# Turning the rounded gate and up weights by transposing transfers instead of TensorE

### What does this kernel compute?

```python
def _quant_weight(w):
    scale = jnp.mean(jnp.abs(w)) + EPS
    wq = jnp.clip(jnp.round(w / scale), -1.0, 1.0)
    return (wq, scale)
...
def _qlinear(x, w):
    wq, ws = _quant_weight(w)
    xq, xs = _quant_act(x)
    y = jnp.einsum('bsi,oi->bso', xq, wq)
    return y * xs * ws
gate = jax.nn.silu(_qlinear(x, w_gate))
up = _qlinear(x, w_up)
return _qlinear(gate * up, w_down)
```

### What was edited?

The sixteen transposes of a piece on TensorE and the copy from PSUM on VectorE are gone. VectorE now clips a piece on both sides in its buffer, the second time in place, and SyncE turns it with one transposing transfer from SBUF to SBUF (512 KB). A buffer is free for piece n + 2 once the transfer of piece n has landed. The turned weights are laid out by piece, (4, 16, 128), instead of (2048), and the feed-forward stage reads a moving operand of four blocks of 128. The transfers stand at fixed places among SyncE's stores and loads, and TensorE waits for all eight before the pipeline starts.

```diff
@@ block.sync
+                def turn(n):
+                    sp.wait_ge(s_q, n + 1)
+                    sp.dma_start(P["gT" if n < 4 else "uT"][:, n % 4, :, :], qb[n % 2], transpose=True).then_inc(s_t[n % 2], 16)
+
                 store_parts(0, 0)
+                turn(0)
                 store_parts(0, 1)
                 load_keys(0, 0)
                 load_queries(0, 0)
+                turn(1)
                 store_parts(0, 2)
                 load_queries(0, 1)
+                for n in (2, 3, 4):
+                    turn(n)
                 store_parts(0, 3)
+                turn(5)
                 sp.wait_ge(s_x1, 32)
                 load_x(1)
                 load_queries(0, 2)
+                turn(6)
                 load_shifts(0, 0)
+                turn(7)
                 store_parts(0, 4)
                 batches(sp, step)
@@ block.tensor
-                def piece(n):
-                    pe.wait_ge(s_q, n + 1)
-                    if n >= 2:
-                        pe.wait_ge(s_e, n - 1)
-                    for c in range(4):
-                        for t in range(4):
-                            ins = nc.tensor.transpose(PT[n % 2][:, 512 * c + 128 * t:512 * c + 128 * t + 128],
-                                                      qb[n % 2][:, 512 * t + 128 * c:512 * t + 128 * c + 128], P["identb"][:])
-                    ins.then_inc(s_t, 1)
...
-                        if (p, unit) in ((0, 2), (0, 5), (0, 8), (1, 5)):
-                            piece({2: 4, 5: 5, 8: 6}[unit] if p == 0 else 7)
-                pe.wait_ge(s_e, 8)
+                for q in s_t:
+                    pe.wait_ge(q, 64)
                 batches(pe, step)
@@ block.vector
                 def quantise(n):
                     dve.wait_ge(s_r, n + 1)
                     if n >= 2:
-                        dve.wait_ge(s_t, n - 1)
-                    nc.vector.tensor_scalar(qb[n % 2], stg[:, n % SLOTS, :], ROUND, 1.0, ALU.subtract, ALU.min).then_inc(s_q, 1)
-
-                def copy_out(n):
-                    dve.wait_ge(s_t, n + 1)
-                    r = n % 4
-                    nc.vector.tensor_scalar(P["gT" if n < 4 else "uT"][:, :, 512 * r:512 * r + 512],
-                                            PT[n % 2].rearrange("p (c x) -> p c x", c=4), -1.0, None, ALU.max).then_inc(s_e, 1)
+                        dve.wait_ge(s_t[n % 2], 16 * (n // 2))
+                    nc.vector.tensor_scalar(qb[n % 2], stg[:, n % SLOTS, :], ROUND, 1.0, ALU.subtract, ALU.min).then_inc(s_qm, 1)
+                    dve.wait_ge(s_qm, n + 1)
+                    nc.vector.tensor_scalar(qb[n % 2], qb[n % 2], -1.0, None, ALU.max).then_inc(s_q, 1)
...
-                for n in (3, 4):
-                    quantise(n)
-                    copy_out(n - 1)
+                quantise(3)
+                quantise(4)
                 for p in range(2):
                     for unit in range(10):
                         maximum(0, p, unit)
...
                         if p == 0:
                             if unit == 3:
                                 quantise(5)
-                            elif unit == 4:
-                                copy_out(4)
-                            elif unit == 6:
+                            elif unit == 7:
                                 quantise(6)
-                            elif unit == 7:
-                                copy_out(5)
-                            elif unit == 9:
-                                copy_out(6)
-                        elif unit == 1:
+                        elif unit == 3:
                             quantise(7)
-                        elif unit == 6:
-                            copy_out(7)
@@ ffn_phase, gate_up
-                            ins = mm(ps[n % 2][:], xqT[par][:, c, :], P[w][:, c, 512 * n:512 * n + 512], start=(c == 0), stop=(c == 3))
+                            ins = mm(ps[n % 2][:], xqT[par][:, c, :], P[w][:, n, c::4, :], start=(c == 0), stop=(c == 3))
```

More of the change, by code:

```diff
@@ L516, in attention_phase @@
         qb = [t[:].rearrange("p c t -> p (c t)").bitcast(BF16)[:, 0:2048] for t in aT]
-        PT = [t[:].rearrange("p a b -> p (a b)").bitcast(BF16) for t in ST]
         mv = m.sb("mv", [128, 24, 2])
@@ L543, in attention_phase @@
         s_q = m.sem("quantised")
-        s_t = m.sem("transposed")
-        s_e = m.sem("copied")
+        s_qm = m.sem("clipped_above")
+        s_t = [m.sem("transposed0"), m.sem("transposed1")]
         C = lambda name, n: Count(m, name, n)
@@ L934, in _ @@
                 for n in range(3):
-                    if n == 2:
-                        piece(0)
                     for c in range(4):
                         project(0, n, c)
-                piece(1)
                 for i in range(3):
                     values(0, i)
-                piece(2)
-                piece(3)
                 for p in range(2):
@@ L1279, in _ @@
                 quantise(1)
-                copy_out(0)
                 rest1(0, 2)
                 quantise(2)
-                copy_out(1)
                 offsets(2)
                 nc.vector.memset(ks[1][KR:KR + 2, :, :], 1.0)
-                for n in (3, 4):
-                    quantise(n)
-                    copy_out(n - 1)
+                quantise(3)
+                quantise(4)
                 for p in range(2):
@@ L1650, in program @@
         ssm_phase(nc, I, P)
-        P["gT"] = m.sb("gT", [128, 4, 2048], BF16)
-        P["uT"] = m.sb("uT", [128, 4, 2048], BF16)
+        P["gT"] = m.sb("gT", [128, 4, 16, 128], BF16)
+        P["uT"] = m.sb("uT", [128, 4, 16, 128], BF16)
         attention_phase(nc, I, P, h0d, xhd, D_, h1d)
```

### What did one profiled run look like?

One profiled execution on the slowest core, in us unless ns is written; L12 is line 12 of the kernel. 1 busy time (PEld: TensorE's weight loads), 2 busy tenths in 40 slices (PEclk: granted clock), 3 DMA queues, 4 the chain that ended last, 5 costly groups with the idle time before them and its releaser, 6 DMA issues. The chain is left out here.

```text
span 1054.9 us, 20422 instructions
## 1 busy us (share of the span) xinstructions
PE 903.5 (86%) x6970; PEld 467.6 (44%) x6970; DVE 724.6 (69%) x1540; ACT 605.0 (57%) x878; POOL 207.0 (20%) x273
## 2 busy tenths in 40 slices
PE   3239855899999998999999999999526999999996
PEld 3138833454454543544544445433113445545542
DVE  6876676857677775777767777674227788888882
ACT  6835456556555654555546565456114777777775
POOL 0059430000011110101011101001011343343330
PEclk9569968799899999999999999999877999999999
DMA  5193099523343532443535335321251121321211
GB/s 184 29 350 140 2 305 303 171 79 118 88 137 117 148 111 86 141 129 94 154 92 145 115 93 148 95 93 52 94 188 72 41 60 60 87 62 60 70 61 40
DMA packets 78600, 121.62 MB, mean 115 GB/s; under 512 B 10624, under 2 KB 44224, under 8 KB 77504
## 3 DMA queue, kind: packets, MB, share of 16 engines
q1 hardware_dynamic: 71936, 107.71, 33.0%
q10 hardware_dynamic: 6592, 12.98, 3.7%
HBM read 81.79 MB, written 38.54 MB: 114 GB/s over the span
## 5 line engine op out<-in xcount | busy, mean ns | idle before, releaser
L1171 DVE TENSOR_REDUCE attention_mx<-attention_R 128x1 f32<-128x320 f32 x640 | 282.6, 483 | 153.0 <-PE attention_R L727 150.1
L1002 ACT ACTIVATE attention_pr<-attention_ST 128x640 f32<-128x640 f32 x160 | 112.6, 705 | 108.6 <-PE attention_ST L747 107.3
L727 PE MATMUL attention_R<-attention_ks,attention_qs 96*128 96x320 bf16 x640 | 154.5, 311 | 22.7 <-DVE attention_mx L1171 13.6
L1002 ACT ACTIVATE room<-attention_ST 128x640 f32<-128x640 f32 x160 | 112.6, 705 | 99.9 <-PE attention_ST L747 95.7
L747 PE MATMUL attention_ST<-attention_qs,attention_ks 98*128 98x320 bf16 (+1 forms) x768 | 143.8, 307 | 0.6 <-ACT room L1002 0.6
L727 PEld LDWEIGHTS attention_R<-attention_ks,attention_qs 96*128 96x128 bf16 x640 | 55.3, 98 | 148.8 <-DVE attention_mx L1171 80.6
L1120 POOL TENSOR_TENSOR attention_qp<-attention_rr,attention_qp 128x320 bf16<-128x320 f32 x40 | 33.0, 825 | 359.9 <-ACT attention_qp L977 359.9
L806 PE MATMUL attention_PJ<-attention_xT,wqT 128*128 128x320 f32 x256 | 95.5, 473 | 6.1 <-DVE attention_rr L1164 4.6
L1186 DVE RECIPROCAL room<-room 128x80 f32<-128x80 f32 x128 | 80.8, 639 | 9.8 <-DMA room<-outs_scratch 9.8
L1429 PE MATMUL ffn_PG<-gT,ffn_xqT 128*128 128x512 bf16 x320 | 85.5, 391 | 2.1 <-issue 1.2
L1598 DVE SCALAR_TENSOR_TENSOR ffn_hid<-ffn_PU,ffn_sc,ffn_sg 128x512 f32<-128x512 f32 x80 | 59.9, 749 | 35.6 <-ACT ffn_sg L1522 34.2
(11 more groups left out here) (222 smaller groups left out, 1477.0 us busy)
## 6 DMA issues: line engine op xcount, KB each, us to landing
attention_qs<-parts_scratch SPq DMA_DIRECT2D x192, 80.0 KB, 2.7
outs_scratch<-room SPq DMA_DIRECT2D x32, 320.0 KB, 2.5
parts_scratch<-attention_qp SPq DMA_DIRECT2D x40, 240.0 KB, 2.3
room<-in_L_ffn_w_down_dram SPq DMA_DIRECT2D x8, 1024.0 KB, 6.5
room<-outs_scratch SPq DMA_DIRECT2D x32, 160.0 KB
attention_aT<-outs_scratch SPq DMA_DIRECT2D x32, 160.0 KB
ffn_ha<-h_scratch SPq DMA_DIRECT2D x20, 256.0 KB, 3.5
ffn_hf<-h_scratch SPq DMA_DIRECT2D x20, 256.0 KB, 2.9
```

The costliest lines, as they stand in the source:

```text
L727: mm(R[:, k, 0:SEQ], qsf[p][0:KR, 128 * t:128 * t + 128], ks[par][0:KR, 2 * p + t // 10, :], start=True, stop=True).then_inc(c_m.sem, 1)
L1002: nc.scalar.activation(pr[p % 2][:, unit // 2, 2 * (unit % 2):2 * (unit % 2) + 2, :], ST[n % 2][:, :, 0:SEQ], ACT.Exp).then_inc(c_e.sem, 1)
L1171: nc.vector.reduce_max(mx[p % 2][:, t:t + 1], R[:, t % 2, 0:SEQ], axis=AX.X).then_inc(c_mr.sem, 1)
```

### What were the times without the change?

| | before |
|---|---|
| median of 3 executions | 1061.35 us (1055.13 to 1064.49) |
| profiled execution: its time / its span | 1056.66 us / 1054.9 us |
| mean granted TensorE clock | 0.926 |
| busy: PE / DVE / ACT / POOL | 86% / 69% / 57% / 20% |
| opening of attention | about 131 to 203.5 us |
| DMA share, 160 to 170 us / 170 to 180 us | 1.05 / 1.06 |
| VectorE busy, 180 to 190 us / 190 to 200 us | 9.85 us / 9.46 us |
| TensorE busy, 160 to 170 us / 204 to 230 us | 4.06 us / 25.58 us |

### What did the forecast say?

The prediction took SyncE's queue order, a crowded DMA system and, from 173.73 us, VectorE's row maxima to set the pace in attention's opening. Its terms, +9 - 3 - 1 + 5 = +10 us, gave 1071 us, range 1061 to 1090.

### What happened to the run time?

Change in run time: +1.8%.

The kernel became slower: 1079.79 us median of 3 (1077.37 to 1082.62) against 1061.35 us (1055.13 to 1064.49), ratio 1.0176, 95% interval 1.0106 to 1.0246. Timed a second time, unedited, in a later group of runs, it took 1083.06 us against 1057.65 us, ratio 1.0243 (1.0194 to 1.0293). The change costs some 18 to 25 us. The profiled execution has a span of 1078.0 us, 23.1 us over the 1054.9 us of before.

A forecast was written before the change was run, and what follows sets the result against it.

The forecast's parts named there:

- The maxima would start late, since piece 4 waits for the transfer of piece 2: Attention's opening, VectorE: piece 4 waits until that transfer, queued behind query loads, has read its buffer; row maxima follow piece 4.
- That delay would be 9 us: Attention's opening: piece 4 would begin at 180.3 instead of 171.46 us, with 1.5 us issue and 5 us to landing.
- The crowd would thin out and give back 3 us ahead of the transfer: Attention's opening, DMA: held-back weight loads let stores leave quicker, moving piece 4 from 183.3 to 180.3 us.
- VectorE and TensorE would give back 3 and 1 us in the maxima: Behind piece 4: four copies less three clippings save 3.1 us on VectorE; dropped transposes perhaps 1 us on TensorE.
- The last transfer and the crowd: 5 us: Before the batches: piece 7's transfer must land first, and the extra 4 MB crowd the loads, costing 5 us.
- Nothing for the feed-forward stage's reading of the weights in blocks of 128: Feed-forward stage: it reads the same bytes in blocks of 128, so no cost was counted.

### Why the range held, and why the loss was larger than forecast

The main cause of the measured loss is the transposing form of the transfers. The rest of the change, with the transfers left out and the weights set to zero, came to 1060.46 us against 1057.65 us (ratio 1.0013, 0.9986 to 1.0039). With plain copies of the same bytes at the same places it came to 1065.21 us against 1057.51 us (1.0070). With transposing transfers it came to 1079.79 us against 1061.35 us (1.0176) and, in a second timing, 1083.06 us against 1057.65 us (1.0243). So of 18 to 25 us, 7.7 us are there with plain copies (2.8 us are there without any transfer, which the interval can't tell from nothing), and the other 11 to 18 us come with turning the bytes on the way. The starts of the batches in the profiles say the same: 203.72 us before, 208.43 without transfers, 212.37 with plain copies, 226.19 with transposing ones.

A transposing transfer differs from the copy in two things: it held SyncE's queue for 2.7 to 7.2 us instead of about 0.5, and it took more of the DMA engines (estimated at 3.4 to 3.9 us of all 16 instead of 1.5 to 1.6). No run separates the two, so how the 11 to 18 us divide between them stays open.

Point by point:

- *The maxima would start late, since piece 4 waits for the transfer of piece 2.* Right. VectorE idled 16.18 us there, and the maxima began at 193.58 instead of 173.73 us.
- *That delay would be 9 us.* This step failed: it was 19.9 us. The transfer of piece 2 was taken at 1.5 us of issue and 5 us to landing, 6.5 us in all; its issue began at 176.89, as forecast, and its buffer was free at 191.71, 14.8 us later. Its issue alone held the queue for 5.9 us, and the transfer of piece 3 went out right behind it, at 182.8, among bulk loads and stores. A plain copy of piece 2 freed the buffer 6.7 us after its issue, so the 6.5 us of the forecast fit a plain copy. The mis-sized price makes up 8 of the 11 us that this step was short, the next step the other 3.
- *The crowd would thin out and give back 3 us ahead of the transfer.* This step failed. The store ahead of the query loads let them go after 3.9 us instead of 8.1, but SyncE had first been held 7.15 us by the transfer of piece 1. The query loads were issued at 174.23, against 174.01 before: no net gain.
- *VectorE and TensorE would give back 3 and 1 us in the maxima.* Too much. The stretch shrank from 29.7 to 28.1 us, 1.6 us. The clips themselves took 0.69 us against a forecast of 0.6. VectorE's busy time in the stretch fell by 1.8 us, from 26.14 to 24.30, and its idle time rose from 3.55 to 3.82. No gain from TensorE shows: it came out of 23 us idle at the lower clock, 0.50 granted from 170 to 190 us and 0.58 from 190 to 200, against 0.92 and 0.74 from 180 to 200 before, and more of its pairs of row products took 0.85 us rather than 0.71. Why VectorE's busy time fell by no more than 1.8 us stays open.
- *The last transfer and the crowd: 5 us.* About right: TensorE waited 4.53 us for the last transfer before the batches, 4.2 us more than the gap at that place before.
- *Nothing for the feed-forward stage's reading of the weights in blocks of 128.* Right: 391 and 385 ns a product in both traces.

The sum in the trace is 19.9 - 1.6 + 4.2 = 22.5 us at the start of the batches, against a forecast of +10 us. The mechanism was the forecast one, a freed buffer that comes late and holds up the maxima; the mis-sized term is the price of a transposing transfer. The range of 1061 to 1090 us held by its width: its middle figure of 1071 us stands for a loss of 10 us, about half of the measured one.

Two cures for the forecast wait did not help. With a third buffer for the rounded pieces the kernel took 1084.09 us (ratio 1.0240): piece 4 still waited 16.92 us, now for the transfer of piece 1. With the transfer of piece 2 moved ahead of the query loads it took 1078.50 us (1.0206): piece 4 began 9.2 us earlier, but pieces 5 and 6 then waited. As long as each transfer keeps its price, the wait moves from one to the next. In the changed kernel SyncE's queue was held for 42.2 us by the eight issues. Why one issue takes 2.72 us at one place and 7.15 us at another stays open; the short ones stand late in the opening, but no run changed the traffic around a transfer alone.

The Trainium skill, page "DMA: Bandwidth & Descriptors", section "Latency and other measured facts", gives 261 GB/s for a transposing transfer with a non-contiguous middle dimension and about 350 to 400 GB/s for a contiguous one. By that page's figures one of 524,288 bytes would take an estimated 2.0 us or 1.3 to 1.5 us. The traces agree with neither: they give the 3.4 to 3.9 us named above (134 to 154 GB/s), beside other traffic, and the measurement decides.

### What carries over to other kernels?

A transfer that transposes is not a copy with a flag: here 512 KB took an estimated 3.4 to 3.9 us of all DMA engines instead of 1.5, and 3 to 7 us of the issuing queue instead of 0.5. Sixteen transposes on TensorE and a copy from PSUM on VectorE had cost 1.06 us and 1.22 us. Before taking work off an engine, look whether the stretch already has a DMA share near 1, and what stands behind the new wait in every queue with a fixed order. If a late transfer frees a buffer, follow what that buffer's user holds up. Ask, too, when the result is needed: the turned weights were first read at 814.7 us, but the transfers had to be over at 226 us, since their source lies in buffers that the batches use. Before the change the DMA share from 204 to 230 us was 0.24; transfers from buffers of their own, placed there, were not tried.

### What did the runs show of the hardware?

VectorE's clip of a 128 x 2048 piece in place, bf16 to bf16, took 0.69 us alone. It took 1.16 to 1.17 us for pieces 0 to 2, when GpSimd was at work. For piece 0, GpSimd's subtraction ended at 149.80 and the clip, begun at 149.18, at 150.34, 0.54 us behind the other's end. In a run in which GpSimd also filled a weight with zeros, a clip took 4.61 us: it began at 161.50, behind a subtraction of GpSimd's begun at 160.91, and a fill of 3.50 us followed that at 162.06; the clip ended 0.55 us after the fill. It goes the other way too: a pass of GpSimd's that takes 0.26 us took 0.70 us beside the clip of piece 1, and the two ended 0.1 us apart. The rounding pass from float32, 1.22 us, did not change beside GpSimd. In these rows the bf16 pass does its work only once GpSimd's instruction is over. The Trainium skill, page "SBUF — State Buffer", section "SBUF: two separate sides", says that VectorE's two-port passes and GpSimd's instructions lock each other out of a shared port pair for a whole instruction, and these rows agree, with the bf16 clip as such a pass and the rounding from float32 as none.

A transposing transfer of 512 KB went in 2080 packets, 252 bytes on average, against 144 packets of 3.6 KB for a copy of the same size from the same buffer. By size in the records of the trace, these are 2048 packets of 256 bytes at a mean of 29 ns each, against 128 packets of 4096 bytes at 192 ns each; the rest are of 4 bytes.
